# Householder step of a tridiagonal reduction: the row of e multiplied on GpSimd, one sum for old and new terms, and half of the splits on GpSimd

### What does this kernel compute?

```python
def _L2_gnn_ref(features, A, W1, b1, W2, b2):
    deg = jnp.sum(A, axis=0) + jnp.sum(A, axis=1) - jnp.diagonal(A)
    d_inv_sqrt = jnp.where(deg > 0, jax.lax.rsqrt(deg), 0.0)
    L = jnp.diag(deg) - A
    L_norm = d_inv_sqrt[:, None] * L * d_inv_sqrt[None, :]
    _, U = jnp.linalg.eigh(L_norm)
    agg = jnp.einsum('mn,bnd->bmd', U.T, features)
    h = jax.nn.relu(agg @ W1 + b1)
    out = h @ W2 + b2
    return jnp.einsum('nm,bmd->bnd', U, out)
...
x = _layernorm(x + _L0_gnn_ref(x, adj, ...))
x = _layernorm(x + _L1_gnn_ref(x, adj, ...))
x = _layernorm(x + _L2_gnn_ref(x, adj, ...))
x = _layernorm(x + _L3_gnn_ref(x, ...))
```

### Which lines change?

In steps 2 and later of a panel the products of the old pairs with row e were made and summed on VectorE one step ahead, behind the dot products. Now ScalarE copies the row from PSUM to SBUF, GpSimd multiplies it with the old pairs, and VectorE sums old and new terms by one longer operation in the step itself. h is computed from nb and alpha, behind v, and the halved alpha is gone; the base sum of y stands behind the dot products. GpSimd splits the first half (rounded down) of A's row blocks in work at the start of a panel, and VectorE the rest.

```diff
-                after("sgn")
-                mark(dve.tensor_tensor(half_alpha, sgn, alpha, ALU.mult), "half_alpha")
...
-                after("half_alpha")
-                mark(dve.scalar_tensor_tensor(out=h, in0=q2, scalar=half_alpha, in1=s, op0=ALU.mult, op1=ALU.add), "h")
                 if j and n > 2:
                     pair_terms()
                 after("nb")
                 mark(dve.scalar_tensor_tensor(out=v[:, c0:C], in0=e, scalar=nb, in1=x, op0=ALU.mult, op1=ALU.add), "v")
+                mark(dve.scalar_tensor_tensor(out=h, in0=nb, scalar=alpha, in1=s, op0=ALU.mult, op1=ALU.add), "h")
                 if j:
-                    mark(scaled(ae_terms[:, c0:C, 1:1 + 2 * new], j - new, new, coef[:, 2 * j:2 * j + 2 * new]), "ae_new")
+                    old = 1 + 2 * (j - new)
+                    mark(scaled(ae_terms[:, c0:C, old:old + 2 * new], j - new, new, coef[:, 2 * j:2 * j + 2 * new]), "ae_new")
...
-                    mark(dve.tensor_reduce(ae, ae_terms[:, c0:C, 0:1 + 2 * new], AX.X, ALU.add), "ae", row)
+                    dve.wait_ge(column_ready, row + 1)
+                    if old > 1:
+                        olds[0] += 1
+                        dve.wait_ge(old_ready, olds[0])
+                    mark(dve.tensor_reduce(ae, ae_terms[:, c0:C, 0:old + 2 * new], AX.X, ALU.add), "ae", row)
...
-                    mark(dve.tensor_reduce(y[:, c0:C], product[:, c0:C, :], AX.X, ALU.add), "y_base")
                     after("v_y")
                     mark(dve.tensor_reduce(pp_sum[:], v_y_ae[:, :, c0:C, :].rearrange("p t c i -> p t (c i)"), AX.X, ALU.add),
                          "pp", row)
+                    mark(dve.tensor_reduce(y[:, c0:C], product[:, c0:C, :], AX.X, ALU.add), "y_base")
...
-                if not last and j >= 2:
-                    rows_made[0] += 1
-                    dve.wait_ge(row_ready, rows_made[0])
-                    mark(scaled(prod_e[:, c0:C, 1:1 + 2 * (j - 1)], 0, j - 1, row_e[:, 0:2 * (j - 1)]), "prod_e", row + 1)
...
-                if not last:
-                    dve.wait_ge(column_ready, row + 2)
-                    if j >= 2:
-                        after("prod_e", row + 1)
-                    mark(dve.tensor_reduce(ae_terms[:, c0:C, 0], prod_e[:, c0:C, 0:1 + 2 * max(j - 1, 0)], AX.X, ALU.add),
-                         "ae_old", row + 1)
...
# VectorE's split, and GpSimd's
-                for i, r in enumerate(range(c0, C)):
-                    dve.wait_ge(cast_ready, n_casts + i + 1)
+                for r in range(c0 + pool_splits(C - c0), C):
+                    dve.wait_ge(cast_ready, casts_before(p) + r - c0 + 1)
...
+                    for r in range(c0, c0 + pool_splits(n)):
+                        pool.wait_ge(cast_ready, casts_before(p) + r - c0 + 1)
+                        pool.tensor_tensor(parts[:, 1, r, o:N], A[:, r, o:N], parts[:, 0, r, o:N], ALU.subtract)\
+                            .then_inc(split_ready, 1)
...
# GpSimd, at the end of a step
+                    if 2 <= j < steps - 1:
+                        old = j - 1
+                        rows_kept += 1
+                        pool.wait_ge(row_kept, rows_kept)
+                        pool.tensor_tensor(ae_terms[:, c0:C, 1:1 + 2 * old].rearrange("p c (j t) -> p c j t", t=2),
+                                           vwv[:, c0:C, 2:2 + old, 0:2],
+                                           row_e_kept[:, (j - 1) % 2, 0:2 * old].rearrange("p (j t) -> p j t", t=2).unsqueeze(1)
+                                           .broadcast_to([P, n, old, 2]), ALU.mult).then_inc(old_ready, 1)
...
# ScalarE, at the end of a step
+                    if 1 <= j < steps - 2:
+                        rows_made += 1
+                        act.wait_ge(row_ready, rows_made)
+                        if rows_made > 2:
+                            act.wait_ge(old_ready, rows_made - 2)
+                        act.copy(row_e_kept[:, j % 2, 0:2 * j], row_e[:, 0:2 * j]).then_inc(row_kept, 1)
```

More of the change, by code:

```diff
@@ L249, in tridiagonal @@
         on_pairs_sum = sb("x_on_pairs_sum", [P, 2 * NB + 4])
-        ae_terms = sb("ae_terms", [P, C, 5])
+        ae_terms = sb("ae_terms", [P, C, 2 * NB + 1])
         xx_sum = sb("xx_sum", [P, 2])
-        prod_e = sb("prod_e", [P, C, 2 * NB + 1])
+        row_e_kept = sb("row_e_kept", [P, 2, 2 * NB])
         corr_ae = sb("corr_ae", [P, 2, C])
@@ L310, in tridiagonal @@
         largest_ready = sem("largest_ready")
+        row_kept = sem("row_e_kept_ready")
+        old_ready = sem("ae_old_ready")
+        split_ready = sem("pool_split_ready")
         block = ctx.enter_context(nc.Block())
-        q, q2, sgn, inv_nb, tau, k2, half_alpha = (sc[:, i:i + 1] for i in range(7))
+        q, q2, sgn, inv_nb, tau, k2 = (sc[:, i:i + 1] for i in range(6))
         v1, v2 = totals[:, 0:1], totals[:, 1:2]
@@ L318, in window, with casts_before, pool_splits @@
             return vwv[:, c].rearrange("p j t -> p (j t)")[:, 8 + start:8 + start + 4 * steps]
+        def casts_before(p):
+            return sum(C - c0 for pp, _, _, c0 in panels if pp < p and c0 < C - 1)
+        def pool_splits(n):
+            return n // 2
         def norm_of(n):
@@ L381, in split @@
                 o = c0 * P
-                n_casts = sum(C - pc0 for pp, _, _, pc0 in panels if pp < p and pc0 < C - 1)
-                for i, r in enumerate(range(c0, C)):
-                    dve.wait_ge(cast_ready, n_casts + i + 1)
+                for r in range(c0 + pool_splits(C - c0), C):
+                    dve.wait_ge(cast_ready, casts_before(p) + r - c0 + 1)
                     mark(dve.tensor_tensor(parts[:, 1, r, o:N], A[:, r, o:N], parts[:, 0, r, o:N], ALU.subtract), "split", p)
-            rows_made = [0]
+            olds = [0]
             def step(j, row, c0, last):
@@ L422, in step @@
                     dve.wait_ge(column_ready, row + 1)
-                    mark(dve.tensor_reduce(ae, prod_e[:, c0:C, 0:1], AX.X, ALU.add), "ae", row)
+                    mark(dve.tensor_reduce(ae, ae_terms[:, c0:C, 0:1], AX.X, ALU.add), "ae", row)
                 elif n <= 2:
@@ L565, in _ @@
             pool.partition_all_reduce(largest[:, 1:2], largest[:, 0:1], P, bass.bass_isa.ReduceOp.max).then_inc(largest_ready, 1)
+            rows_kept = 0
             for p, base, steps, c0 in panels:
                 n = C - c0
+                o = c0 * P
                 pool.wait_ge(opened, p + 1)
                 link(pool.memset(x_rest[:], 0.0))
+                if n > 1:
+                    for r in range(c0, c0 + pool_splits(n)):
+                        pool.wait_ge(cast_ready, casts_before(p) + r - c0 + 1)
+                        pool.tensor_tensor(parts[:, 1, r, o:N], A[:, r, o:N], parts[:, 0, r, o:N], ALU.subtract)\
+                            .then_inc(split_ready, 1)
                 for j in range(steps):
@@ L677, in norm, with coefs @@
                 last.then_inc(norm_ready, 1)
-            def coefs(row, j):
+            def coefs(row, j, rows):
                 pe.wait_ge(newest_ready, row - row // NB)
+                pe.wait_ge(row_kept, rows)
                 pe.wait_ge(dve_did, pos["on_pairs", row])
@@ L696, in products @@
                 return last
-            changed = 0
+            splits = 0
+            rows_made = 0
             pe.wait_ge(opened, 1)
             for p, base, steps, c0 in panels:
+                splits += pool_splits(C - c0)
                 n = C - c0
@@ L708, in _ @@
                     if 2 <= j < steps - 1:
-                        if j > 2:
-                            pe.wait_ge(dve_did, pos["prod_e", row])
                         row_of(row + 1, j - 1)
+                        rows_made += 1
                     if j:
@@ L716, in _ @@
                         pe.wait_ge(dve_did, pos["split", p] if n > 1 else pos["changed", p, C - 1])
+                        pe.wait_ge(split_ready, splits)
                     if n > 1:
@@ L723, in _ @@
                         if j:
-                            coefs(row, j)
+                            coefs(row, j, rows_made)
                         products(c0, range(middle, C)).then_inc(product_ready, 1)
@@ L825, in _ @@
                             act.wait_ge(dve_did, pos["changed", p, C - 1])
-                        act.copy(prod_e[:, c0:C, 0], A[:, c0:C, row + 1]).then_inc(column_ready, 1)
+                        act.copy(ae_terms[:, c0:C, 0], A[:, c0:C, row + 1]).then_inc(column_ready, 1)
                     act.wait_ge(norm_ready, row + 1)
@@ L837, in _ @@
                     if j + 1 < steps:
-                        act.wait_ge(dve_did, pos["ae_old" if j else "ae", row])
-                        act.copy(prod_e[:, c0:C, 0], A[:, c0:C, row + 2]).then_inc(column_ready, 1)
+                        act.wait_ge(dve_did, pos["ae", row])
+                        act.copy(ae_terms[:, c0:C, 0], A[:, c0:C, row + 2]).then_inc(column_ready, 1)
                     if n > 1:
```

### What did one profiled run look like?

One profiled execution on the slowest core, in us unless ns is written; L12 is line 12 of the kernel. 1 busy time (PEld: TensorE's weight loads), 2 busy tenths in 40 slices (PEclk: granted clock), 3 DMA queues, 4 the chain that ended last, 5 costly groups with the idle time before them and its releaser, 6 DMA issues. The chain is left out here.

```text
span 4133.2 us, 70754 instructions
## 1 busy us (share of the span) xinstructions
PE 3384.3 (82%) x18245; PEld 2325.1 (56%) x18245; DVE 3246.6 (79%) x19948; ACT 1471.3 (36%) x5505; POOL 985.2 (24%) x3537
## 2 busy tenths in 40 slices
PE   3666678888888898899999688778876999969975
PEld 3555665666666677677777533333232666645633
DVE  6988988878888777787777799999988999322375
ACT  1233333333333333333333265354476111242305
POOL 2332322332333333332222254233350000000000
PEclk9955555555555555555555599899997999979967
DMA  3000000000000000000000000000000000000001
GB/s 83 2 2 2 2 2 2 1 2 1 1 2 1 1 1 1 1 1 1 1 1 1 1 1 1 1 1 1 1 1 1 1 1 1 1 0 1 1 0 41
DMA packets 14162, 17.19 MB, mean 4 GB/s; under 512 B 407, under 2 KB 10046, under 8 KB 13758
## 3 DMA queue, kind: packets, MB, share of 16 engines
q1 hardware_dynamic: 13758, 12.67, 1.1%
HBM read 8.47 MB, written 4.19 MB: 3 GB/s over the span
## 5 line engine op out<-in xcount | busy, mean ns | idle before, releaser
L577 POOL TENSOR_SCALAR x_scaled<-vwv,sc 128x4 f32<-128x4 f32 (+3 forms) x510 | 177.6, 348 | 1106.1 <-DVE corr_ae L442 530.6
L735 PEld LDWEIGHTS totals<-pp_sum,ones 128*128 128x128 f32 x768 | 191.5, 310 | 355.9 <-DVE pp_sum L457 353.0
L1416 DVE SCALAR_TENSOR_TENSOR lanes<-lanes,rows,piv 128x60 f32<-128x60 f32 x1536 | 361.1, 281 | 5.9
L735 PE MATMUL totals<-pp_sum,ones 128*128 128x2 f32 x768 | 224.5, 362 | 166.1 <-DVE pp_sum L457 162.1
L833 ACT ACTIVATE vwv<-v,sc 128x8 f32<-128x8 f32 (+3 forms) x510 | 152.3, 299 | 584.5 <-DVE sc L437 584.5
L1424 DVE SCALAR_TENSOR_TENSOR piv<-piv,off,lanes 128x60 f32<-128x60 f32 x1536 | 357.3, 269 | 0.0
L694 PEld LDWEIGHTS product<-x_parts,A_parts 128*128 128x128 f16 x7424 | 327.6, 115 | 36.9 <-DVE A_parts L385 23.7
L683 PE MATMUL on_all<-x_on_pairs_sum,ones 128*128 128x4 f32 (+30 forms) x988 | 306.7, 404 | 50.5 <-ACT x_on_pairs_sum L846 24.0
L1080 PE MATMUL gate_ps<-h_sb,u 128*128 128x512 f32 (+1 forms) x504 | 322.1, 747 | 30.0 <-ACT gate L1256 29.9
L694 PE MATMUL product<-x_parts,A_parts 128*128 128x3 bf16 x7424 | 302.3, 168 | 24.1 <-DVE A_parts L385 22.7
L683 PEld LDWEIGHTS on_all<-x_on_pairs_sum,ones 128*128 128x128 f32 x988 | 247.6, 311 | 74.6 <-ACT x_on_pairs_sum L846 35.4
(11 more groups left out here) (531 smaller groups left out, 8782.9 us busy)
## 6 DMA issues: line engine op xcount, KB each, us to landing
out_dram<-x_sb SPq DMA_DIRECT2D x4, 1024.0 KB, 6.9
adj_sb<-adj_dram SPq DMA_DIRECT2D x1, 1024.0 KB, 6.1
alpha<-L_gnn_alpha_train_dram SPq DMA_DIRECT2D x1, 256.0 KB
w<-L_gnn_Wg_dram SPq DMA_DIRECT2D x2, 64.0 KB
w<-L_gnn_W_dram SPq DMA_DIRECT2D x2, 64.0 KB
edge_row<-L_gnn_src_dram SPq DMA_DIRECT2D x1, 128.0 KB
edge_row<-L_gnn_dst_dram SPq DMA_DIRECT2D x1, 128.0 KB
x_sb<-x_dram SPq DMA_DIRECT2D x4, 0.5 KB, 10.4
```

Source lines behind the costliest of these rows:

```text
L577: link(pool.tensor_scalar(x_scaled[:, c0:C], x, tau, inv_nb, ALU.mult, ALU.mult))
L735: pe.matmul(totals[:, 0:2], k.ones[:], pp_sum[:], start=True, stop=True).then_inc(dot_ready, 1)
L1416: pair(dve.scalar_tensor_tensor(out=term[:, way, :], in0=flat, scalar=rows[:, way, row:row + 1], in1=poly[:, b, way, s + 1, :], op0=ALU.su ...
```

### How fast was the old version?

| | |
|---|---|
| median of three runs | 4143.21 us |
| lowest and highest | 4140.4 and 4146.3 us |
| the profiled execution's own time | 4134.89 us |
| its span in the trace | 4133.2 us |
| VectorE busy | 3246.6 us (79%) |
| TensorE busy | 3384.3 us (82%) |
| ScalarE busy | 1471.3 us (36%) |
| GpSimd busy | 985.2 us (24%) |

### What happened to the run time?

Run time went up by 2.8%.

The changed kernel took 4257.56 us (median of four runs, 4253.04 to 4261.95) against 4143.06 us for the kernel before beside it. The ratio is 1.0276, with a 95% interval of 1.0258 to 1.0294: 114.5 us, or 2.8%, slower.

A forecast was written before the change was run, and what follows sets the result against it. The prediction took a serial ring of VectorE and TensorE to set the time of the 510 Householder steps. Its terms, 4143 + 82 - 8 - 8, gave near 4209 us; it took 4205, range 4150 to 4245.

The forecast's parts named there:

- the side: Whether the changed kernel is slower or faster than the kernel before: slower 0.79, within 0.2% 0.07, faster 0.14.
- The forecast's own sum: Whole kernel: 4143 + 82 - 8 - 8, near 4209 us; 4205 was taken.
- work behind the dot products is covered by TensorE: Householder steps: the removed old-row multiply and sum behind the dot products mostly become VectorE idle time.
- 8 us were forecast for late steps: Late steps with three or four row blocks gain from the removed work: 80 steps at 0.1, 8 us.
- the halving of alpha only filled a latency: Householder steps on VectorE: removing the halving of alpha gives nothing.
- The price of h behind v: Householder steps: h behind v holds VectorE for 0.12 us, about 0.08 a step on the mean.
- early steps win back: Ahead of the pair multiply: only early steps regain h's time, since later ones wait for the coefficients anyway.
- The longer sum: Row e's sum before the dot products must read all pairs: about 0.08 us more a step on the mean.
- 8 us back from giving GpSimd half of the splits: TensorE's 23.7 us wait for the splits: GpSimd's half can give back part, about 8 us.
- the ring: Serial chain of the 510 steps: VectorE up to the dot products, TensorE spreading them, VectorE making the next x.

### Why was the prediction right about the side and wrong about the size?

The main cause of the loss is the new h: made from nb and set behind v, it costs 0.19 us between v and the reciprocal of nb in each of 510 steps (95.6 us by the starts of the operations), of which the steps get only 14 us back between nb and v, and some 8 behind the dot products with one row block. With the old h put back alone the kernel took 4178.8 us instead of 4257.6, so 78.8 of the 114.5 us lost are h's; with the new h alone in the kernel before it took 4217.6 instead of 4140.2, a loss of 77.5, of which 9 stand in a stretch (dot products to x, three row blocks) that didn't grow in the changed kernel.

The prediction was 4205 us in a range of 4150 to 4245. The kernel came out slower, as forecast, but by 114.5 us and not by 62. The forecast's own sum was 4209 us; no reason is given for the 4 us to 4205. Step by step:

- **That work behind the dot products is covered by TensorE: right.** Removing the multiply of the old pairs by row e and its sum, 217 us of VectorE's busy time, shortened the stretch from the dot products to x by 9.4 us with two to four row blocks (8 us were forecast for late steps). A step with 12 pairs and four blocks needs 0.97 us there before and after.
- **That the halving of alpha only filled a latency: right.** q2 to nb is 0.26 us with and without it.
- **The price of h behind v, put at 0.08 us a step or 41 us: the term that failed.** It was 0.15 net, 79 us by the run with the old h put back. The 0.12 us that h holds VectorE was read rightly (0.13). What the term left out is the wait of h's reader: the reciprocal of h, which before found h long done, now waits for it, which adds 0.04 to 0.06 us a step. So the stretch is 0.19 us longer and not 0.12, some 34 us more in 510 steps. And the term let early steps win back some 20 us; between nb and v it was 14, of which 12.7 with three or four row blocks. With one or two the pair multiply stands ahead of nb, and what follows nb is a wait of 0.19 us for it, in which the old h, which doesn't need nb, fitted at no cost. With h still made from nb but moved ahead of the pair multiply the kernel took 4226.2 us, so 31 of h's 79 us are its place, and the other 47 come from its need of nb.
- **The longer sum, 0.08 us a step or 41 us: near.** With the sum cut to five elements a row block (the rest of the terms left out) the changed kernel took 4222.2 us, 35.4 less.
- **8 us back from giving GpSimd half of the splits: wrong.** TensorE's wait for VectorE's splits fell only from 23.7 to 17.2 us, and GpSimd stood idle for 7.6 us ahead of its first split, which gave a new wait of 9.6 us. By the starts the ends of panels are 2.1 us shorter and the first step is 6.8 longer.
- **Not foreseen: 15.3 us between x and q with one row block.** The trace puts it down to ScalarE's copy ahead of the root and to an x that took 272 ns instead of 225 beside GpSimd's multiply; no run left out either.

With the old h and the short sum together the kernel took 4151.7 us, 11.5 above the kernel before. In that trace the steps are 6.4 us longer than before, which the last two points, less what the stretch behind the dot products gained, account for; the rest lies behind the steps, where the change does nothing, and is unexplained. The one operation of h, 0.21 us long and no longer than before, outweighed two removed operations with 217 us of busy time between them, because it moved onto the ring and they had been off it.

### What carries over to other kernels?

On an engine that sets a serial chain, first mark which waits between dependent operations are filled: an operation that needs only an early value is free there, and the same operation made from a later value, with one operation saved, is not. Price a moved operation by the start-to-start time at its new place plus what its reader now waits, and ask for each form of the loop (here three or four row blocks against one or two) whether the old place really falls free. Work that an engine did while it had to wait for another engine anyway brings almost nothing when it is taken away, and where it is put instead it can delay something short, as the copy did the root.

### What did the runs show of the hardware?

- A VectorE operation that has nothing left to wait for started inside the one ahead: v 0.17 us after the start of a multiply of 0.26, the next operation 0.13 us after the start of h, which takes 0.21. The Trainium skill (VectorE: DVE Perf Modes, Two Vector instructions with no wait between them) describes which instructions are held until all earlier ones have finished; the starts here agree that others are not.
- x, which reads two tensors from SBUF, took 0.32 us where a GpSimd multiply started with it, against 0.22 elsewhere. In the steps with one row block it took 225 ns on the mean of the 30 in which no GpSimd multiply overlapped it, and 287 in the 96 in which one did. The Trainium skill (GPSIMD Engine Reference, Specifications) says that GpSimd shares SBUF interfaces with VectorE and contends with VectorE instructions that have two SBUF inputs; the trace agrees, though no run took the multiply alone away.
- GpSimd's first tensor operation started 7.6 us behind the first MODIFY_POOL_CONFIG instruction in the changed kernel and 7.4 in the kernel before, whatever the operation was (a split, and a product by two scalars).
